# Queries and keys of an attention block turned once a tile and spread to the image blocks through memory

## The diff under test

Queries and keys of a tile are scaled once, without the threefold copy (114 x 512, on GpSimd), and turned by four transposes of 128 columns. ScalarE moves them, with their gains and offsets, in three instructions to a staging tile of 128 x 684. The sync engine stores that to memory (rows of 1,368 bytes), and, when the store has landed, loads it by six DMAs of 32 partitions, a query and a key block for each image (256 rows of 152 bytes, or of 304 bytes, each). Only the filled blocks of `qd_sb` are written; it is set to zero once. The block buffers are three instead of two, and the loop over the tiles is unrolled. VectorE has no part in the moves any more. Queries and keys are prepared three tiles ahead instead of two. The store, the three value loads and the six block loads of a tile stand in the same instruction stream.

```diff
-            qd_sb = early_sb("qd_sb", 2 * NH // 2 * T, fp32)
-            kc_sb = early_sb("kc_sb", 2 * CH, fp32)
+            qd_sb = early_sb("qd_sb", QRING * NH // 2 * T, fp32)
+            kc_sb = early_sb("kc_sb", QRING * CH, fp32)
...
-        kn_sb = sb("kn_sb", 2 * IPT * D)
+        kn_sb = sb("kn_sb", 2 * 512)
...
+        stage_sb = patch_sb[:, G * 512:G * 512 + 4 * QKW]
...
-        def attn_tiles(eng, step):
-
-            step(0, 0)
-            step(1, 1)
-            with eng.Fori(1, 4) as i:
-                step(2 * i, 0)
-                step(2 * i + 1, 1)
-            for t in range(8, NT):
+        def attn_tiles(step):
+
+            for t in range(NT):
...
+        def stage(t):
+            return stage_sb[:, t % 2 * 2 * QKW:(t % 2 + 1) * 2 * QKW].rearrange("p (h c) -> p h c", h=2)
+
+        def att_bank(t):
+            return bank[2][:, 0:2 * T] if t >= NT - 2 else bank[1][:, 256:256 + 2 * T]
...
+            def store_qk(t):
+                if t == 0:
+                    sp.wait_ge(q_cleared, 3)
+                sp.wait_ge(stage_set, t + 1)
+                if t >= QRING:
+                    sp.wait_ge(d_qk[t % QRING], 96 * (t // QRING))
+                sp.dma_start(qk_dram[t % QRING].rearrange("(h p) c -> p h c", h=2), stage(t)).then_inc(d_stage[t % 2], 16)
+
+            def load_qk(t):
+                sp.wait_ge(d_stage[t % 2], 16 * (t // 2 + 1))
+                if t >= QRING:
+                    sp.wait_ge(scored, 2 * (t - QRING + 1))
+                s = t % QRING
+                rows = qk_dram[s].rearrange("(n r) c -> r n c", r=32)
+                for i in range(IPT):
+                    r = slice(32 * i, 32 * i + 32)
+                    qd = qd_sb[r, s * NH // 2 * T:(s + 1) * NH // 2 * T].rearrange("p (n m) -> p n m", m=T)
+                    sp.dma_start(qd[:, :, SEQ * i:SEQ * (i + 1)], rows[:, :, SEQ * i:SEQ * (i + 1)]).then_inc(d_qk[s], 16)
+                    sp.dma_start(kc_sb[r, s * CH:(s + 1) * CH].rearrange("p (n c) -> p n c", c=2 * SEQ),
+                                 rows[:, :, T + 2 * SEQ * i:T + 2 * SEQ * (i + 1)]).then_inc(d_qk[s], 16)
+
             for t in range(NT):
+                if t in (8, 9, 10):
+                    store_qk(t - 8)
                 sp.wait_ge(v_kept_cr, t + 3)
                 if t >= RING:
                     sp.wait_ge(d_v[t % RING], 16 * (t // RING))
                 sp.dma_start(v_dram[t * T:(t + 1) * T, :], v_sb[0:T, t * D:(t + 1) * D]).then_inc(d_v[t % RING], 16)
                 if 1 <= t <= RING:
                     load_v(t - 1)
+                if t in (8, 9, 10):
+                    load_qk(t - 8)
             sp.dma_start(aT_sb[:, :], gens_t).then_inc(d_gen, 16)
-            for t in range(RING, NT):
-                load_v(t)
+            for t in range(3, NT):
+                store_qk(t)
+                if t + 1 < NT:
+                    load_v(t + 1)
+                load_qk(t)
...
-                    pool.wait_ge(q_turned, t - 1)
-                q, r = qk_sb[0:T, t * 2 * D:t * 2 * D + D], rs_sb[0:T, 2 * t * RW:(2 * t + 1) * RW]
-                scaled(pool, qn_sb[0:T, t % 2 * IPT * D:(t % 2 + 1) * IPT * D], q, r).then_inc(qn_set, 1)
-
-            def norm_k(t):
-                pool.wait_ge(kn_set, t)
-                pool.wait_ge(k_turned, t - 1)
-                k, r = qk_sb[0:T, t * 2 * D + D:(t + 1) * 2 * D], rs_sb[0:T, (2 * t + 1) * RW:(2 * t + 2) * RW]
-                scaled(pool, kn_sb[0:T, t % 2 * IPT * D:(t % 2 + 1) * IPT * D], k, r).then_inc(kn_set, 1)
+                    pool.wait_ge(qk_turned, t - 1)
+                pool.tensor_tensor(qn_sb[0:T, t % 2 * 2 * D:(t % 2 + 1) * 2 * D].rearrange("p (g d) -> p g d", d=HD),
+                                   qk_sb[0:T, t * 2 * D:(t + 1) * 2 * D].rearrange("p (g d) -> p g d", d=HD),
+                                   rs_sb[0:T, t * 2 * NH:(t + 1) * 2 * NH].unsqueeze(2).broadcast_to([T, 2 * NH, HD]),
+                                   ALU.mult).then_inc(qkn_set, 1)
...
-            def keep_q(t, s):
-                act.wait_ge(q_turned, t + 1)
-                if behind(t, 2):
-                    act.wait_ge(scored, 2 * t - 2)
-                for i in range(IPT):
-                    r, c = slice(32 * i, 32 * i + 32), slice(SEQ * i, SEQ * (i + 1))
-                    qd = qd_sb[r, s * NH // 2 * T:(s + 1) * NH // 2 * T].rearrange("p (n m) -> p n m", m=T)
-                    last = nc.scalar.activation(qd[:, :, c], banks[0][r, :].rearrange("p (n m) -> p n m", m=128)[:, :, c], ACT.Identity,
-                                                scale=col_sb[r, C_GQ:C_GQ + 1], bias=col_sb[r, C_BQ:C_BQ + 1])
-                last.then_inc(q_kept, 1)
-
-            def keep_k_part(s, i, a):
-                src, dst, c = k_part(s, i, a)
-                return nc.scalar.activation(dst, src, ACT.Identity, scale=col_sb[c, C_GK + a:C_GK + a + 1],
-                                            bias=col_sb[c, C_BK + a:C_BK + a + 1])
-
-            def keep_k(t, s):
-                act.wait_ge(k_turned, t + 1)
-                keep_k_part(s, 0, 0)
-                keep_k_part(s, 0, 1).then_inc(ka_kept, 1)
+            def keep_qk(t):
+                act.wait_ge(qk_turned, t + 1)
+                if t >= 2:
+                    act.wait_ge(d_stage[t % 2], 16 * (t // 2))
+                nc.scalar.activation(stage(t)[:, :, 0:T], bank[2][:, 0:2 * T].rearrange("p (h m) -> p h m", h=2), ACT.Identity,
+                                     scale=col(C_GQ), bias=col(C_BQ))
+                src = bank[2][:, 2 * T:4 * T].rearrange("p (h i m) -> p h i m", h=2, i=IPT)
+                dst = stage(t)[:, :, T:QKW].rearrange("p h (i a m) -> p h i a m", i=IPT, a=2)
+                for a in range(2):
+                    last = nc.scalar.activation(dst[:, :, :, a, :], src, ACT.Identity, scale=col(C_GK + a), bias=col(C_BK + a))
+                last.then_inc(stage_set, 1)
...
-            def norm_k(t, s):
-                if behind(t, 2):
-                    dve.wait_ge(k_turned, t - 1)
-                k, r = qk_sb[0:T, ds(t * 2 * D + D, D)], rs_sb[0:T, ds((2 * t + 1) * RW, RW)]
-                scaled(nc.vector, kn_sb[0:T, s * IPT * D:(s + 1) * IPT * D], k, r).then_inc(kn_set, 1)
-
-            def keep_k_part(s, i, a):
-                src, dst, c = k_part(s, i, a)
-                return nc.vector.tensor_scalar(dst, src, col_sb[c, C_GK + a:C_GK + a + 1], col_sb[c, C_BK + a:C_BK + a + 1],
-                                               ALU.mult, ALU.add)
-
-            def keep_k(t, s):
-                dve.wait_ge(k_turned, t + 1)
-                if behind(t, 2):
-                    dve.wait_ge(scored, 2 * t - 2)
-                keep_k_part(s, 2, 0)
-                keep_k_part(s, 2, 1)
-                keep_k_part(s, 1, 0)
-                keep_k_part(s, 1, 1).then_inc(kv_kept, 1)
...
-            def turn_q(t, s):
-                pe.wait_ge(qn_set, t + 1)
+            def turn_qk(t):
+                pe.wait_ge(qkn_set, t + 1)
                 if behind(t, 1):
-                    pe.wait_ge(q_kept, t)
-                if behind(t, 3):
-                    pe.wait_ge(pT_kept, 2 * t - 4)
-                for n in range(NH // 2):
-                    at = s * IPT * D + n * 96
-                    last = nc.tensor.transpose(banks[0][0:96, n * 128:n * 128 + T], qn_sb[0:T, at:at + 96], identT)
-                last.then_inc(q_turned, 1)
-
-            def turn_k(t, s):
-                pe.wait_ge(kn_set, t + 1)
-                if behind(t, 1):
-                    pe.wait_ge(ka_kept, t)
-                    pe.wait_ge(kv_kept, t)
-                if behind(t, 4):
-                    pe.wait_ge(attT_kept, t - 3)
-                if behind(t, 5):
-                    pe.wait_ge(h1_added_c1, t - 3)
-                for n in range(NH // 2):
-                    at = s * IPT * D + n * 96
-                    last = nc.tensor.transpose(banks[1][0:96, n * 128:n * 128 + T], kn_sb[0:T, at:at + 96], identT)
-                last.then_inc(k_turned, 1)
+                    pe.wait_ge(stage_set, t)
+                for n in range(4):
+                    at = t % 2 * 2 * D + n * 128
+                    last = nc.tensor.transpose(bank[2][:, n * T:(n + 1) * T], qn_sb[0:T, at:at + 128], identT)
+                last.then_inc(qk_turned, 1)
...
-            def scores(t, s):
-                pe.wait_ge(q_kept, t + 1)
-                pe.wait_ge(ka_kept, t + 1)
-                pe.wait_ge(kv_kept, t + 1)
+            def scores(t):
+                pe.wait_ge(d_qk[t % QRING], 96 * (t // QRING + 1))
                 for hf in range(2):
                     pe.wait_ge(shifted_cr, 2 * t + hf + 1)
                     nc.tensor.matmul(bank[4 + hf][0:T, 0:CH // 2], idb_sb[0:T, :], mask8, start=True, stop=False, skip_group_check=True)
                     for n in range(4):
-                        q0, k0 = (s * NH // 2 + 4 * hf + n) * T, s * CH + (4 * hf + n) * 2 * SEQ
```

(183 more changed lines are left out.)

## What the kernel has to compute

```python
q = (x @ Wq.T).reshape(N, L, H, D).transpose(0, 2, 1, 3)   # N 32, L 38, H 16, D 16
k = (x @ Wk.T).reshape(N, L, H, D).transpose(0, 2, 1, 3)
v = (x @ Wv.T).reshape(N, L, H, D).transpose(0, 2, 1, 3)
q = _layernorm(q, gq, bq)
k = _layernorm(k, gk, bk)
scores = jnp.einsum('nhld,nhmd->nhlm', q, k) * SM_SCALE
scores = jnp.where(causal, scores, NEG)
attn = jax.nn.softmax(scores, axis=-1)
out = jnp.einsum('nhlm,nhmd->nhld', attn, v)
return out.transpose(0, 2, 1, 3).reshape(N, L, EMB) @ Wo.T + bo
```

## Baseline

| | before |
|---|---|
| time, median of 3 runs | 330.31 us (328.62 to 331.7) |
| span of the profiled execution | 328.4 us |
| PE busy | 310.3 us, 94% |
| DVE busy | 204.2 us, 62% |
| ACT busy | 165.5 us, 50% |
| POOL busy | 164.1 us, 50% |
| chain that ended last: PE / SPq / DMA | 58% / 16% / 10% |
| largest line of the chain | SPq L353, 13% |

### Its profile

How to read it: one execution, slowest core, us unless ns; L and a number is a source line. 1 busy time by engine, 2 the same in 40 slices (tenths; PEclk the granted TensorE clock), 3 DMA queues, 4 the chain that set the end, 5 groups by cost and what they waited for, 6 DMA issues and landing times.

```text
span 328.4 us, 6322 instructions
## 1 busy us (share of the span) xinstructions
PE 310.3 (94%) x1924; PEld 263.4 (80%) x1924; DVE 204.2 (62%) x549; ACT 165.5 (50%) x383; POOL 164.1 (50%) x170
## 2 busy tenths in 40 slices
PE   4999999989999999979999899999999999999995
PEld 4987556669888888868788788999998999989773
DVE  0256548889988888998988269678512232222476
ACT  0201544796766677475443674424253456554273
POOL 2001555735988778568002257777683345532351
PEclk9999999999999999999997999999999999999999
DMA  7581611112411111129523366564642366671563
GB/s 244 177 311 55 240 36 58 55 56 86 151 49 47 46 47 46 48 74 411 226 98 96 96 179 197 151 172 124 178 137 104 89 200 205 186 221 63 177 200 94
DMA packets 19959, 44.57 MB, mean 136 GB/s; under 512 B 2292, under 2 KB 12210, under 8 KB 19676
## 3 DMA queue, kind: packets, MB, share of 16 engines
q1 hardware_dynamic: 16380, 36.36, 34.0%
q0 software_dynamic: 2400, 6.56, 6.5%
q10 hardware_dynamic: 1152, 1.32, 1.3%
HBM read 37.01 MB, written 7.22 MB: 135 GB/s over the span
## 4 chain that ended last, share of the span: by engine, by line
PE 58%; SPq 16%; DMA 10%; DVE 9%; POOL 3%; issue 3%; ACT 1%; DVEq 1%; POOLq 0%; ACTq 0%
SPq L353 13%; PE banks L1674 12%; PE banks L1683 11%; PE banks L1588 11%; PE banks L1367 8%; PE banks L1412 5%; DMA vrep_sb<-v_rows 3%; PE banks L1417 3%; DVE h_sb L1355 2%; PE banks L1581 2%; DMA v_rows<-v_sb 2%; SPq L360 2%; DMA qk_sb<-y_rows 2%; PE banks L1661 2%; PE banks L1623 1%
## 5 line engine op out<-in xcount | busy, mean ns | idle before, releaser
L1674 PE MATMUL banks<-qn_sb,w_sb 128*128 128x128 f32 x400 | 49.0, 276 | 0.8 <-issue 0.8
L1674 PEld LDWEIGHTS banks<-qn_sb,w_sb 128*128 128x128 f32 x400 | 46.7, 192 | 1.3 <-issue 1.2
L1683 PE MATMUL banks<-w_sb,sq_sb 128*128 x200 | 47.1, 379 | 0.0
L531 POOL DMA_INDIRECT y_rows<-pT_sb,sidx_sb x25 | 24.8, 992 | 42.6 <-DVE pT_sb L1288 42.0
L525 POOL DMA_INDIRECT qn_sb<-z_rows,gidx_sb x25 | 26.7, 1068 | 37.4 <-DVE gidx_sb L1190 20.6
L723 ACT ACTIVATE qn_sb<-banks,col_sb 128x128 f32<-128x128 f32 x50 | 20.1, 454 | 42.2 <-PE banks L1661 42.2
L1288 DVE TENSOR_TENSOR pT_sb<-banks,p_sb 128x256 f32<-128x256 f32 x25 | 10.6, 425 | 48.3 <-PE banks L1683 42.3
L1683 PEld LDWEIGHTS banks<-w_sb,sq_sb 128*128 128x128 f32 x200 | 36.7, 190 | 4.3
L734 ACT ACTIVATE sq_sb<-banks,col_sb 128x128 f32<-128x128 f32 x100 | 31.3, 364 | 15.2 <-PE banks L1674 12.3
L1367 PE MATMUL banks<-patch_sb,wtok_sb 128*128 128x252 f32 (+1 forms) x120 | 26.1, 380 | 4.3 <-DMA wtok_sb<-in_w_tok 4.3
L1367 PEld LDWEIGHTS banks<-patch_sb,wtok_sb 128*128 128x128 f32 x120 | 22.7, 206 | 6.6 <-DMA wtok_sb<-in_w_tok 4.3
(11 more groups left out here) (251 smaller groups left out, 640.3 us busy)
## 6 DMA issues: line engine op xcount, KB each, us to landing
w_sb<-in_w SPq DMA_DIRECT2D x25, 512.0 KB
w_sb<-in_w SPq DMA_DIRECT2D x1, 4096.0 KB, 12.5
vrep_sb<-v_rows SPq DMA_DIRECT2D x33, 114.0 KB
patch_sb<-in_patches SPq DMA_DIRECT2D x3, 756.0 KB, 4.5
qk_sb<-y_rows SPq DMA_DIRECT2D x10, 224.0 KB, 5.7
v_rows<-v_sb SPq DMA_DIRECT2D x11, 114.0 KB
z_rows<-h_sb SPq DMA_DIRECT2D x11, 114.0 KB
out_rows<-h_sb SPq DMA_DIRECT2D x10, 112.0 KB
```

The costliest lines, as they stand in the source:

```text
L531: pool.indirect_dma_start(out=y_dram, out_offset=bass.IndirectOffsetOnAxis(ap=sidx_sb[:, j:j + 1], axis=0), in_=ys_sb[:, s * D:(s + 1) * D ...
L1674: last = nc.tensor.matmul(bank[2 + 2 * s + c // 2][:, (c % 2) * 128:(c % 2 + 1) * 128], w1_sb[:, w0:w0 + 128], xsT_sb[:, (2 * s + k) * 128 ...
L1683: last = nc.tensor.matmul(bank[6 + s][:, 0:D], hidT_sb[:, s * HID + k * 128:s * HID + (k + 1) * 128], w2_sb[:, ds(e * 4 * D + k * D, D)], ...
```

## Timing with the edit

New time over old: 1.152, so slower.

| | before | after |
|---|---|---|
| time, median of 4 runs | 329.54 us (328.62 to 331.7) | 380.3 us (377.66 to 381.86) |
| ratio | | 1.152, 95% interval 1.146 to 1.159 |
| span of the profiled execution | 328.4 us | 375.5 us |
| issue of the load that waits for the end of attention | 145.56 us | 193.26 us |

A forecast was written before the change was run, and what follows sets the result against it. Two limits lay close in attention: value loads on two DMA engines (7.1 us a tile) and TensorE. Start 105 us, plus 50, 34 and a 15 us tail, gave 204 against 145.6, 59 us more: 390 us, range 364 to 430.

The forecast's parts named there:

- The main cause: Attention's sync queue: new store and six loads join value loads on two busy engines, 10 to 12 us a tile.
- The later start: Before the steady attention loop: three rounds of store, landing wait and six loads, 7 us each, from 84 to 105 us.
- The pace: Attention loop: seven tiles of values at 7.1 us (50 us), eight of queries and keys at 4.3 us (34 us).
- The term for the short rows: New block loads: 96 rows per engine a tile at 25 to 45 ns; with the store, 3 to 5 us.
- The tail: From last load issue to the end of attention: some 15 us, against 11.5 us before.
- The gain that didn't come: Attention, per tile: 12 of 16 transposes fall away, 3.1 us of TensorE; four evictions, 2.3 us of VectorE.
- The clock: TensorE in attention: idle, it may lose clock, which would add time; no size given.
- the rival explanations: Attention's pace: set by the store's landing wait in one stream, or by TensorE at half clock; no chances given.

## Afterwards

### Why the prediction was right, and which terms were off

The prediction was slower by 59 us, 390 us, with a range of 364 to 430; the kernel took 380.3 us.

**The main cause** of the loss is that the new transfers were added to a queue whose two DMA engines the value loads already filled. The value loads of 38 partitions took 7.1 us a tile, 21 of them 49.7 us without a pause, at a DMA share of 0.14, 2.2 of 16 engines. With each of them issued as two loads, of 32 and of 6 partitions, the sync queue took a tile's value loads in 2.33 us, and the changed kernel took 336.74 us instead of 380.3: 43.6 of the 50.8 us were gone, by an edit that touches neither queries nor keys. With the same edit in the kernel before, a tile's values moved within 3 us at a DMA share of up to 0.56, so the work had spread over more engines. The prediction named this cause: it had the new transfers queue up behind the value loads on two engines. The Trainium skill, DMA: Bandwidth & Descriptors, section Why a DMA increments its semaphore by 16 and not by 1, says that a DMA runs on the largest number of engines up to 16 that divides the slowest dimension of both sides. By that rule a load of 38 partitions runs on 2 engines and one of 32 on 16; the split run agrees.

**The later start.** The prediction said that the first three sets of store, landing and loads, standing among the value stores, would be done at 105 us. They were issued by 102 us, and the first scores moved from 67.7 to 90.9 us. The store at the head of this waited for its turn behind four tiles of value loads until 77.1 us; with the loads split it was issued at 59.8 us and the first scores came at 68.9 us. So the mechanism was right. That the sum came within 3 us is in part luck: it had three sets of 7 us begin at 84 us, and they began at 77.1 us and took 8.3 us each.

**The pace.** The prediction added 7.1 us of value loads to 4.3 us of short rows and store, 11.4 us a tile, on two full engines. Measured were 10.4 us. The two engines were in fact full: in one turn of the steady part, cut into stretches of 1 us, the DMA share never fell under the 0.13 of the value loads alone. From 107 to 177 us it did so in four of 70 such stretches, where it was 0.09 to 0.12. The term for the short rows was too large: 10.4 less 7.1 leaves 3.3 us, not 4.3. The trace's records of single rows point the same way. From 107 to 175 us a row of 152 bytes took 16 ns in the mean, one of 304 bytes 24 ns and one of 1,368 bytes 61 ns, so 48, 48 and 16 of them, the share of one of 16 engines, are an estimated 2.9 us a tile. Where the other 0.4 us went is not shown. The chain of waits shows a turn as the landing of the store (4.7 us) and six loads taken in 5.2 to 5.9 us. That doesn't make the landing the limit here: the value loads issued behind the store run on meanwhile, and six loads that are taken in 2.8 us when the rings are empty are held back behind them.

**The tail.** 15 us were predicted from the last issue to the end of attention; it was 10.6 us (182.66 to 193.26), about the 11.5 us of before. The three terms together make the end of attention come 11 us earlier than forecast: 3 us at the start, 3 us in the eight tiles (80.6 us from 102.1 to 182.7 us, where 84 were predicted) and 4 us in the tail. That is why 390 was too high by 10.

**The gain that didn't come.** Twelve transposes of TensorE and the moves of VectorE did fall away, VectorE's busy time from 204 to 177 us. No time came of it: even with the value loads split on both sides the change costs 7.8 us (336.74 against 328.98 us). With the split, a turn of the changed kernel is 7.1 us, the store's landing of some 4.2 us and six issues of mostly 0.45 us, and from 82 to 120 us the chain of waits consists of these two alone. The kernel before needed no more for a tile, 7.1 us, and the first turns of the changed kernel are longer. The work left the engines and came back as waiting in one stream. That this wait is the second limit is read from the chain; the run that moved the loads behind it changed the order too much to test it.

**The clock.** The prediction held that an idle TensorE may lose clock and that this would add. It did lose it, 0.50 (1.2 GHz) from 80 to 120 us after 21 us without work. But with additional matmuls that kept it at a mean of 0.98, the kernel took 381.86 us, not less. The clock was a consequence of the waiting, and no time hung on it here. The Trainium skill, TensorE: Matmul & The Clock Gate, section What's actually happening, describes a clock that is halved unless the array is kept busy; the 0.50 of the trace agrees.

**What the rival explanations got.** Moving store and block loads to ScalarE's queue gave only 374.54 us. The 21 value loads, alone in the sync queue, slowed from 49.7 us in the kernel before to 62.6 us, and the store's landing from 4.7 to 6.9 us. The Trainium skill, DMA: Bandwidth & Descriptors, section Rules for kernel authors, says that spreading DMAs over issuing engines only saves issue time, since they share the 16 DMA engines; the slower loads of this run agree. Placing the block loads a turn behind the store, so that no one waits for its landing, made it slower (390.85 us without the split, 349.52 with it), because it used up the three tiles of lead. What the pace would be with the wait gone and the lead kept was not measured.

### What to carry to other kernels

Before a transfer is added to a queue, look at the length of the issues already in it and at the DMA share in that stretch: loads of 2.4 us at a share of 0.14 filled two engines, while the other 14 were idle. Ask how many partitions a DMA has: 32 and 6 instead of 38 was worth 43.6 us here, with the new transfers in place, and 0.4% without them. And a trip through memory in the sync engine's order cost a landing of some 4 us a turn even with the engines free; it pays only where the turn it makes, 7.1 us here, is shorter than the one it replaces. A wait that ends a chain isn't yet the limit: look at what the engines behind it do in the meantime.

### What the runs showed of the hardware

Short rows were cheaper than the prediction had them, 25 to 45 ns. In the steady part of the changed kernel the records of single rows have a mean of 16 ns for 152 bytes, 24 ns for 304, 49 ns for 1,024 and 61 ns for 1,368. A row of 1,024 bytes cost 41 ns by the queue's pace (2.37 us for 57 rows on each of two engines), so records overlap a little, and the means are rather too high than too low. And two queues on the same two engines slowed each other: the value loads by a quarter (49.7 to 62.6 us for 21), the store's landing by a half (4.7 to 6.9 us).
